# Leaving out waits for semaphore counts that an engine has already waited for

**Trace summary.** How to read it: one execution, slowest core, us unless ns; L and a number is a source line. 1 busy time by engine, 2 the same in 40 slices (tenths; PEclk the granted TensorE clock), 3 DMA queues, 4 the chain that set the end, 5 groups by cost and what they waited for, 6 DMA issues and landing times.

```text
span 224.5 us, 6962 instructions
## 1 busy us (share of the span) xinstructions
PE 207.8 (93%) x2170; PEld 173.5 (77%) x2170; DVE 183.7 (82%) x667; ACT 172.1 (77%) x663; POOL 140.3 (62%) x302
## 2 busy tenths in 40 slices
PE   7889999999999999999999999999989999998840
PEld 3568988999988799799778988798786899884310
DVE  3573775579879789988998999989988897999984
ACT  4799988987798796889699889986668867646730
POOL 5464535637568775777468766975648847547452
PEclk9999999999999999999999999999999999999997
DMA  4988745555742324002400555445460000000001
GB/s 99 252 256 191 181 110 134 149 149 137 172 107 52 105 55 108 0 7 49 108 1 4 123 140 127 109 116 102 127 154 13 5 25 15 16 0 1 12 23 35
DMA packets 33716, 20.05 MB, mean 89 GB/s; under 512 B 20497, under 2 KB 31249, under 8 KB 33681
## 3 DMA queue, kind: packets, MB, share of 16 engines
q1 hardware_dynamic: 32992, 19.35, 34.2%
q10 hardware_dynamic: 688, 0.26, 0.4%
HBM read 14.16 MB, written 5.24 MB: 86 GB/s over the span
## 4 chain that ended last, share of the span: by engine, by line
PE 49%; DVE 14%; DMA 9%; SPq 8%; issue 7%; ACT 7%; POOL 5%; POOLq 0%; DVEq 0%; ACTq 0%
PE ps L966 8%; DMA k_stack<-qk_scratch 5%; PE ps L931 5%; PE ps L843 4%; PE ps L1048 4%; SPq L276 4%; PE ps L898 4%; PE ps L920 4%; PE ps L989 4%; DMA ctx_sb<-in_ctx_dram 3%; PE ps L900 2%; PE ps L877 2%; PE ps L857 2%; DVE acc L2488 2%; ACT probs L1707 2%
## 5 line engine op out<-in xcount | busy, mean ns | idle before, releaser
L2373 DVE TENSOR_REDUCE neg_max<-ps 128x4 f32<-128x512 f32 x64 | 43.1, 677 | 4.7 <-PE ps L900 4.4
L1707 ACT ACTIVATE probs<-ps 128x512 f32<-128x512 f32 x64 | 38.4, 606 | 4.8 <-PE ps L920 4.5
L464 POOL TENSOR_TENSOR lrs<-mv,neghalf 128x1 f32<-128x1 f32 x48 | 26.5, 553 | 24.0 <-DVE mv L2418 8.4
L464 POOL TENSOR_TENSOR rs<-ss,neghalf 128x1 f32<-128x1 f32 x48 | 27.1, 567 | 20.7 <-ACT junk L1626 20.5
L966 PE MATMUL ps<-xT,guT 128*128 128x128 f32 x256 | 34.0, 276 | 0.0
L1048 PE MATMUL ps<-w_moe,y2T 128*128 128x512 f32 x64 | 32.6, 599 | 0.4 <-ACT terms L1786 0.4
L966 PEld LDWEIGHTS ps<-xT,guT 128*128 128x128 f32 x256 | 31.2, 192 | 0.3
L524 POOL TENSOR_SCALAR_AFFINE_SELECT probs<-probs 128x600 f32<-128x600 f32 x32 | 24.2, 758 | 8.1 <-ACT probs L1707 7.8
L898 PE MATMUL ps<-k_stack,q_stack 125*128 125x128 bf16 x256 | 24.9, 219 | 1.3 <-DMA k_stack<-qk_scratch 1.3
L920 PE MATMUL ps<-q_stack,k_stack 128*128 128x128 bf16 x256 | 24.8, 219 | 0.0
L920 PEld LDWEIGHTS ps<-q_stack,k_stack 128*128 128x128 bf16 x256 | 18.8, 99 | 3.8 <-issue 2.3
(11 more groups left out here) (156 smaller groups left out, 584.9 us busy)
## 6 DMA issues: line engine op xcount, KB each, us to landing
q_stack<-qk_scratch SPq DMA_DIRECT2D x48, 96.0 KB
k_stack<-qk_scratch SPq DMA_DIRECT2D x48, 96.0 KB
qk_scratch<-qk_parts SPq DMA_DIRECT2D x16, 192.0 KB, 2.2
ctx_sb<-in_ctx_dram SPq DMA_DIRECT2D x4, 256.0 KB, 3.5
qk_scratch<-qk_parts SPq DMA_DIRECT2D x16, 64.0 KB, 2.4
out_dram<-x_all SPq DMA_DIRECT2D x16, 64.0 KB, 1.6
x_all<-in_x_dram SPq DMA_DIRECT2D x2, 256.0 KB, 3.1
raw<-in_L_ffn_Wi_dram SPq DMA_DIRECT2D x1, 512.0 KB, 6.0
```

The lines of the kernel that those rows point to most:

```text
L464: nc.gpsimd.tensor_tensor(dst, src, neghalf[:], ALU.pow).then_inc(S[rsd], 1)
L1707: nc.scalar.activation(probs[:, b, n, :, :], view("probs", 4 * k + n), ACT.Exp, scale=HD ** -0.5).then_inc(S["att_p"], 1)
L2373: nc.vector.tensor_reduce(neg_max[:, b, QUARTER * n:QUARTER * n + QUARTER], view("scores", 4 * k + n), AX_X, ALU.max, negate=True).then_in ...
```

**Old kernel.**

| what | value |
|---|---|
| time, median of 3 | 226.49 us (225.88 to 227.01) |
| span of the profiled execution | 224.5 us |
| TensorE matmul busy | 207.8 us, 93% |
| TensorE weight load busy | 173.5 us, 77% |
| VectorE busy | 183.7 us, 82% |
| ScalarE busy | 172.1 us, 77% |
| GpSimd busy | 140.3 us, 62% |
| instructions | 6962 |

**Computes.**

```python
x = x + min_gru(rmsnorm(x, w_rms_mix), Wg, bg, Wv, bv, Wd, bd)
x = x + sliding_attn(rmsnorm(x, w_rms_attn), Wqkv, Wo)      # 16 heads of 8, causal within the tile
x = x + glu_ffn(rmsnorm(x, w_rms_ffn), Wgate, Wup, Wout)    # hidden size 512
...
x = _layernorm(x + _L0_attn_ref(x, ...), axis=-1)           # the three lines above
x = _layernorm(x + _L0_xattn_ref(x, ctx_1024, ctx_1024, mask_SxS2_fk0, ...), axis=-1)
x = _layernorm(x + _L0_ffn_ref(x, L0_ffn_Wr, L0_ffn_Wi, L0_ffn_Wo), axis=-1)  # 8 experts, top 2
```

**Change tried.**

`after` keeps, per engine and semaphore, the highest count that the engine has been made to wait for, and leaves the wait out where the new count is not above it. 222 of the 945 waits of TensorE's program fall away, and 70 on VectorE, ScalarE and GpSimd. Nothing else is touched: the order of the stages, the banks, the operands and the semaphores' increments are as before.

```diff
+        passed = {}
+
         def after(eng, name, n):
 
-            if n > 0:
+            if n > passed.get((eng, name), 0):
                 eng.wait_ge(S[name], n)
+                passed[eng, name] = n
```

**After the run.** Change in run time: +0.37%.

The change does not make the kernel faster: it is slower by 0.37%, 227.38 us against 226.63 us in runs side by side (ratio 1.0037, 95% interval 1.002 to 1.0053). Two further measurements of the same kernel gave 1.0013 (0.9984 to 1.0042) and 1.0024 (1.0000 to 1.0048); the kernel before against itself gave 1.0000 (0.9976 to 1.0023). The ratios are worked out from all fast executions, so they differ by up to 0.2% from the ratios of the medians.

A forecast was written before the change was run, and what follows sets the result against it. TensorE was taken to carry 49% of the chain, the rest spread over other engines and DMA. Saving 1.2 us of 5.2 us stepping time gave 226.5 - 1.2 = 225.3 us; predicted 225.2 us, range 222.8 to 226.9.

The forecast's parts named there:

- fills in the part bound by TensorE stand against each other: In the part TensorE bounds, whole fills follow without gaps (49.06 + 0.23 = 49.29); a wait less gives nothing there.
- the price: Time for stepping over waits on TensorE: 5.2 us over 110 us of chain, of which 1.2 us would be saved.
- the weight loads' gaps put down to issue: From 37 to 86 us, three largest groups, 1.0 + 0.7 + 0.6 = 2.3 us in 10 gaps, taken as sequencer behind.
- The single gap that the prediction quoted: Before a values product, which has three waits: 0.17 us, taken as time to step over waits.
- The share: 222 of TensorE's 945 waits go, 23%; 23% of the 5.2 us was to go with them.
- The other side: TensorE runs ahead, one more query and key DMA round trip, some 3 us, joins the chain: about 228 us; slower 0.08.

**Why the prediction was wrong.**

The main cause: a met wait costs this TensorE next to nothing, because its sequencer steps over it while earlier matmuls still run (539 wait instructions more cost 6.8 ns each), and the little that was saved was lost again in waiting for DMA. Leaving 163 wait instructions out of TensorE's program, and 60 out of the others', gained about 0.5 us by the traces (0.13 us each from 20 to 44 us and from 175 to 200 us on TensorE, 0.2 us from 131 to 141 us by the other engines' waits). Over the same profiles TensorE's idle time for the query and key stacks, which come by DMA, rose by 1.0 us, from 1.4 us to 2.4 us in the mean. Set side by side from 20 to 200 us, two profiles of the kernel before and three of the changed one differ by +1.0 us of idle time for stacks, -0.5 us of other idle time and -0.3 us of time in which TensorE was not idle: 0.2 us slower. Measured were 0.1 to 0.4%, or 0.3 to 0.8 us. That the waits are hidden is shown; what makes the loss of 0.1 to 0.4% is only partly so.

**What was right.** The prediction said that fills in the part bound by TensorE stand against each other and that a wait less gives nothing there. With 539 wait instructions added, one per fill, the kernel took only 3.7 us more, 6.8 ns each, and with 52 added to the change, 30 behind the nine matmuls at the start and 22 ahead of fills of several matmuls, no cost could be measured (ratio 1.0001 to the kernel before). Between 175 and 200 us some 22 wait instructions fell away and gained 0.14 us, 6 ns each.

**The step that failed: the price.** The prediction took the weight loads' gaps put down to issue for time spent on waits, scaled 2.3 us in 49 us up to 5.2 us, and took 23% of it. Those gaps were something else: with 36 wait instructions gone from that stretch (37 to 86 us) the two groups of 0.7 and 0.6 us did not change, and the third, 1.0 us, came out as 0.8 us of waiting for GpSimd. The single gap that the prediction quoted, 0.17 us before a values product, ended in both kernels 0.05 to 0.07 us after GpSimd had finished the operand. Nor do the gaps follow the number of waits: over the whole execution these three groups have 4.4 us of issue before the change, and 6.1 us with two wait instructions added to every fill, which made the kernel 15.8 us slower. "Issue" is time for which the profile shows no releaser; it is not the price of stepping. Nor is a gap of weight loads a gap of TensorE: before the `probs` fills (L920) the rows by line have 3.8 us of idle weight loading and 0.0 us of idle matmul (groups by line, the kernel before):

```profile
L920 PE MATMUL ps<-q_stack,k_stack 128*128 128x128 bf16 x256 | 24.8, 219 | 0.0
L920 PEld LDWEIGHTS ps<-q_stack,k_stack 128*128 128x128 bf16 x256 | 18.8, 99 | 3.8 <-issue 2.3 <-DVE neg_max L2373 0.4 <-ACT y2T L1768 0.3
```

The share was not what failed: of the separate wait instructions even 43% went, 163 of 381. The price of 1.2 us should have been 0.3 us on TensorE, with about 0.2 us from the other engines.

**The step that was missing: what the gain runs into.** The write and the stacks of query and key parts pass through DRAM on a queue whose pace TensorE doesn't set. The prediction put this at nothing in its sum. In two profiles of the kernel before TensorE idled 1.3 and 1.5 us there, in three of the changed one 2.5, 2.1 and 2.5 us. When one or two wait instructions were added per fill instead, that idle time fell to 0.7 and 0.2 us: it trades against TensorE's own pace. It does not give the time by itself, since the profile with TensorE's waits kept up to 47 us has 3.3 us, at a ratio of 0.9992.

**The other side was named, and mis-sized.** The prediction gave 228 us and 8% to a further DMA round trip on the chain. DMA's share of the chain was 9% and 6% in two profiles before and 13%, 10% and 13% in three after, but TensorE's idle time grew by 1.0 us over several stacks, not by one trip of 3 us. A measured part of it is code: a shorter program has its 16 KB pieces of code fetched at other moments, and a scratch write with a piece in it took 3.16 us for 2.33 us. Over the whole kernel that is more a shuffle than a loss. With a piece moved into the write of the last of the 16 tiles the next one left the stack behind it; the two transfers together took about 1 us longer, but over that stretch, from 141 to 175 us, the three changed profiles moved by -0.25, +0.09 and +0.35 us against the kernel before, and its own second profile by -0.17 us.

**What stays open.** The loss couldn't be pinned on a part of the change: with TensorE's waits alone left out the ratio was 1.0008, with the others' alone 0.9987, with TensorE's waits put back up to 47 us 0.9992 and from there on 0.9997, each uncertain by 0.2%; the full change measured beside the last two was at 1.0013, uncertain by 0.3%. One profile of the kernel before differs from another by 0.3 us at the end, three of the changed one by up to 1.1 us. How much of the extra idle time at the stacks is arriving earlier and how much is landing later was not separated.

The Trainium skill gives TensorE a queue 64 deep, in Advanced Engine Details and Errata, section Engine Queue Depths. No run here measured that depth; what they show is that one extra instruction per fill is nearly covered by what is in flight (6.8 ns each) and a second less so (22 ns), and that of 208 in a row behind nine matmuls some 30 are covered and the others cost 0.11 us each.

**What to carry to other kernels.**

Before pruning waits, add some: one more met wait per stage, timed, gives a slope, and a slope of some ns per instruction on an engine that is 93% busy says that pruning won't pay. Redundant waits are worth taking out ahead of the shortest stages, such as single transposes, and where nothing is in flight, where one costs 0.11 us. Read a weight load's idle time beside the matmul's on the same line before calling it a gap, and profile the unchanged kernel twice before explaining 0.7 us of a program whose chain crosses DRAM.

**What the runs showed of the hardware that I had not expected.**

- 208 met wait instructions behind nine warming matmuls cost 19.4 us, 52 cost 2.3 us and 30 next to nothing. In the trace they start 0.106 us apart; some 30 fit behind the nine matmuls, and each further one costs 0.11 us.
- A 16 KB code packet occupied its DMA engine for 0.9 to 2.0 us, and a write of query and key parts to DRAM that was under way landed 0.8 us later in the median, up to 2.2 us later.
- The same program fetched its code at other moments from one execution to the next: 43.5, 41.5 and 42.5 us for the same piece in three profiles of the change.
